# Step sizes of a selective scan: relu, absolute value and 1+e on ScalarE with PSUM buffers, and gate products on 64 rows

### What does this kernel compute?

```python
proj = jnp.einsum('bth,eh->bte', h, inproj_w)
u, gate = (proj[..., :D], proj[..., D:])
...
u = jax.nn.silu(uc + conv_b[None, :, None]).swapaxes(1, 2)
ssm = jnp.einsum('btd,ed->bte', u, xproj_w)
dt_r, Bm, Cm = (ssm[..., :R], ssm[..., R:R + N], ssm[..., R + N:])
dt = jax.nn.softplus(jnp.einsum('btr,dr->btd', dt_r, dtproj_w) + dtproj_b)
A = -jnp.exp(A_log)
y = selective_scan(u, dt, A, Bm, Cm, Dp)
y = y * jax.nn.silu(gate)
```

### What does the change do?

In `project`, ScalarE reads the step-size product from PSUM twice for each half, with the bias added: relu goes to `steps`, the absolute value to `drive`; VectorE no longer handles it. The gate product of half 0 uses rows 0 to 63 of the weights and of `flipped`, that of half 1 rows 64 to 127, where the weights are now repeated in place of zeros. In `softplus`, 1 + e and its logarithm are kept in PSUM, the exponential of a chunk is issued just ahead of the logarithm of the one before it, and VectorE's link between its first two operations is gone; relu and absolute value are not made there any more.

```diff
@@ -436,7 +436,9 @@
                             mm.then_inc(u_sum.sem, 1)
                             pe.wait_ge(g_done.sem, g_done.at(b - 1))
                             for h in range(2):
-                                mm = pe.matmul(g_ps[:, h, 0:T], W(f"in_g{l}", h * P, (h + 1) * P), flipped[:, b, PADL:PADL + T],
+
+                                r = slice(D * h, D * h + D)
+                                mm = pe.matmul(g_ps[:, h, 0:T], W(f"in_g{l}", h * P, (h + 1) * P)[r, :], flipped[r, b, PADL + h:PADL + h + T],
                                                start=True, stop=True)
                             mm.then_inc(g_sum.sem, 1)
                             if follows:
@@ -455,9 +457,17 @@
 
                     @block.scalar
                     def _(act):
-                        for x in (u_done, g_done):
+                        for x in (u_done, g_done, dt_done):
                             act.sem_inc(x.sem, x.buffers)
                         act.activation(decay[:, 0, :], W(f"a_log{l}"), ACT.Exp).then_inc(exps, 1)
+
+                        def step_sizes(b):
+                            act.wait_ge(dt_sum.sem, dt_sum.at(b))
+                            for h in range(2):
+                                act.activation(steps[:, h, b, :], dt_ps[:, h, 0:T], ACT.Relu, bias=W(f"dt_b{l}", h, h + 1))
+                                ins = act.activation(drive[:, h, b, :], dt_ps[:, h, 0:T], ACT.Abs, bias=W(f"dt_b{l}", h, h + 1))
+                            ins.then_inc(dt_done.sem, 1)
+
                         for b in range(0, B):
                             act.wait_ge(u_sum.sem, u_sum.at(b))
                             act.sem_inc(bearer, 1)
@@ -469,6 +479,9 @@
                             for h in range(2):
                                 ins = act.activation(gates[:, h, b, :], g_ps[:, h, 0:T], ACT.Silu)
                             ins.then_inc(g_done.sem, 1)
+                            if b > 0:
+                                step_sizes(b - 1)
+                        step_sizes(B - 1)
 
                     @block.sync
                     def _(sp):
@@ -480,8 +493,7 @@
                     @block.vector
                     def _(dve):
                         chain = Chain(nc, ctx, dve, f"project_chain{l}")
-                        for x in (low_done, dt_done):
-                            dve.sem_inc(x.sem, x.buffers)
+                        dve.sem_inc(low_done.sem, low_done.buffers)
                         for half in range(2):
 
                             ps = slice(half * D, half * D + D)
@@ -495,16 +507,8 @@
                         dve.wait_ge(exps, 1)
                         dve.tensor_scalar(decay[:, 1, :], decay[:, 0, :], -1.0, None, ALU.mult)
 
-                        def step_sizes(b):
-                            dve.wait_ge(dt_sum.sem, dt_sum.at(b))
-                            for h in range(2):
-                                ins = dve.tensor_scalar(steps[:, h, b, :], dt_ps[:, h, 0:T], W(f"dt_b{l}", h, h + 1), None, ALU.add)
-                            ins.then_inc(dt_done.sem, 1)
-
-                        def parts(b, follows):
+                        def parts(b):
                             chain.loop(b, 3)
-                            if follows:
-                                step_sizes(b - 1)
                             dve.wait_ge(low_sum.sem, low_sum.at(b))
                             dve.tensor_copy(low[:, b, :], low_ps[:, 0:T]).then_inc(low_done.sem, 1)
                             dve.wait_ge(low_done.sem, low_done.at(b))
@@ -516,54 +520,56 @@
                             dve.tensor_tensor(bc_parts[64:96, b, :], rest[64:96, :], middle[64:96, :], ALU.subtract)
                             chain.close()
 
-                        parts(0, False)
-                        for b in range(1, B):
-                            parts(b, True)
-                        step_sizes(B - 1)
+                        for b in range(B):
+                            parts(b)
 
             def softplus(l):
-
-
 
                 batches = B // 4
                 with ExitStack() as ctx:
-                    def flat(t):
-                        return t[:, :, :, :].rearrange("p b j d -> p (b j d)")[:, 0:2 * batches * T].rearrange("p (k b t) -> p k b t", k=2, b=batches)
-
-                    one_plus, logs = flat(scratch), flat(normed)
-                    log_ready = ctx.enter_context(nc.semaphore(f"log_ready{l}"))
-                    log_used = ctx.enter_context(nc.semaphore(f"log_used{l}"))
-                    abs_ready = ctx.enter_context(nc.semaphore(f"abs_ready{l}"))
+                    one_plus = ctx.enter_context(nc.psum_tensor(f"one_plus{l}", [P, 2, 2, 512], F32))
+                    logs = ctx.enter_context(nc.psum_tensor(f"logs{l}", [P, 2, 2, 512], F32))
+
+                    def semaphore(n):
+                        return ctx.enter_context(nc.semaphore(f"{n}{l}"))
+
+                    exped, raised, log_ready = semaphore("exped"), semaphore("raised"), semaphore("log_ready")
+                    lost_ready, log_added, steps_ready = semaphore("lost_ready"), semaphore("log_added"), semaphore("steps_ready")
                     block = ctx.enter_context(nc.Block())
                     chunks = [(h, slice(batches * k, batches * k + batches)) for h in range(2) for k in range(4)]
 
                     @block.scalar
                     def _(act):
-                        chain = Chain(nc, ctx, act, f"softplus_chain{l}")
+                        def exp(i):
+                            h, bs = chunks[i]
+                            act.activation(drive[:, h, bs, :], drive[:, h, bs, :], ACT.Exp, scale=-1.0).then_inc(exped, 1)
+
+                        exp(0)
                         for i, (h, bs) in enumerate(chunks):
-                            act.wait_ge(abs_ready, i + 1)
-                            chain.link(act.activation(drive[:, h, bs, :], drive[:, h, bs, :], ACT.Exp, scale=-1.0))
-                        for i, (h, bs) in enumerate(chunks):
+                            act.wait_ge(exped, i + 1)
                             if i > 1:
-                                act.wait_ge(log_used, i - 1)
-                            chain.link(act.activation(one_plus[:, i % 2, :, :], drive[:, h, bs, :], ACT.Identity, bias=1.0))
-                            act.activation(logs[:, i % 2, :, :], one_plus[:, i % 2, :, :], ACT.Ln).then_inc(log_ready, 1)
+                                act.wait_ge(steps_ready, i - 1)
+                            act.activation(one_plus[:, i % 2, :, 0:T], drive[:, h, bs, :], ACT.Identity, bias=1.0).then_inc(raised, 1)
+                            if i + 1 < len(chunks):
+                                exp(i + 1)
+                            act.wait_ge(raised, i + 1)
+                            act.activation(logs[:, i % 2, :, 0:T], one_plus[:, i % 2, :, 0:T], ACT.Ln).then_inc(log_ready, 1)
 
                     @block.vector
                     def _(dve):
-                        chain = Chain(nc, ctx, dve, f"steps_chain{l}")
-                        for h, bs in chunks:
-                            dve.scalar_tensor_tensor(drive[:, h, bs, :], steps[:, h, bs, :], -1.0, steps[:, h, bs, :], ALU.mult, ALU.max).then_inc(abs_ready, 1)
                         for i, (h, bs) in enumerate(chunks):
+                            lost = one_plus[:, i % 2, :, 0:T]
                             dve.wait_ge(log_ready, i + 1)
-                            chain.link(dve.scalar_tensor_tensor(one_plus[:, i % 2, :, :], one_plus[:, i % 2, :, :], 1.0, drive[:, h, bs, :], ALU.subtract, ALU.subtract))
-                            chain.link(dve.scalar_tensor_tensor(steps[:, h, bs, :], steps[:, h, bs, :], 0.0, logs[:, i % 2, :, :], ALU.max, ALU.add))
-                            dve.tensor_tensor(steps[:, h, bs, :], steps[:, h, bs, :], one_plus[:, i % 2, :, :], ALU.subtract).then_inc(log_used, 1)
+                            dve.scalar_tensor_tensor(lost, lost, 1.0, drive[:, h, bs, :], ALU.subtract, ALU.subtract).then_inc(lost_ready, 1)
+                            dve.tensor_tensor(steps[:, h, bs, :], steps[:, h, bs, :], logs[:, i % 2, :, 0:T], ALU.add).then_inc(log_added, 1)
+                            dve.wait_ge(lost_ready, i + 1)
+                            dve.wait_ge(log_added, i + 1)
+                            dve.tensor_tensor(steps[:, h, bs, :], steps[:, h, bs, :], lost, ALU.subtract).then_inc(steps_ready, 1)
 
                     @block.gpsimd
                     def _(pool):
                         for i, (h, bs) in enumerate(chunks):
-                            pool.wait_ge(log_used, i + 1)
+                            pool.wait_ge(steps_ready, i + 1)
                             pool.tensor_tensor(drive[:, h, bs, :], steps[:, h, bs, :], conv_in[:, h, bs, :], ALU.mult)
 
             def scan(l):
@@ -2346,7 +2352,7 @@
         row(f"norm_w{l}", a["L0_attn_norm_w"][l])
```

(2 more changed lines are left out.)

### What does the profiler show before the change?

How to read it: one execution, slowest core, us unless ns; L and a number is a source line. 1 busy time by engine, 2 the same in 40 slices (tenths; PEclk the granted TensorE clock), 3 DMA queues, 4 the chain that set the end, 5 groups by cost and what they waited for, 6 DMA issues and landing times. The chain is left out here.

```text
span 2354.9 us, 28440 instructions
## 1 busy us (share of the span) xinstructions
PE 1689.6 (72%) x10010; PEld 1081.5 (46%) x10010; DVE 1563.1 (66%) x2473; ACT 907.8 (39%) x1686; POOL 765.8 (33%) x623
## 2 busy tenths in 40 slices
PE   3727877772677773756899999932599996957387
PEld 2413444341344341634577777721244445736365
DVE  5689999858999997855355445366666663651445
ACT  3435444434444442222343443311466662320132
POOL 0059888702888883000000000100356660000000
PEclk9959999986899997778799999855799997968689
DMA  3025444400544442000000000000000000000000
GB/s 126 7 52 127 118 114 113 102 5 2 121 116 119 120 114 77 25 1 0 1 2 2 2 2 2 2 0 0 1 1 1 1 1 1 1 3 8 4 1 14
DMA packets 42834, 88.70 MB, mean 38 GB/s; under 512 B 8005, under 2 KB 25669, under 8 KB 42053
## 3 DMA queue, kind: packets, MB, share of 16 engines
q1 hardware_dynamic: 42693, 86.89, 14.2%
HBM read 84.57 MB, written 1.53 MB: 37 GB/s over the span
## 5 line engine op out<-in xcount | busy, mean ns | idle before, releaser
L730 DVE TENSOR_TENSOR_SCAN hidden<-keep,add_ps 128x746 f32<-128x746 f32 x256 | 423.6, 1692 | 4.4 <-ACT add_ps L703 2.5
L698 ACT ACTIVATE keep<-steps,decay 128x744 f32<-128x744 f32 x256 | 234.3, 916 | 242.9 <-DVE hidden L730 242.8
L657 PE MATMUL y_ps<-flipped,early_weights 128*128 128x512 f32 (+3 forms) x512 | 193.0, 500 | 65.6 <-POOL flipped L782 65.6
L1461 DVE TENSOR_REDUCE f_tops<-f_s_ps 128x1 f32<-128x256 f32 (+2 forms) x384 | 134.9, 413 | 139.6 <-PE f_s_ps L1295 139.4
L782 POOL TENSOR_TENSOR flipped<-hidden,c_all 128x746 f32<-128x746 f32 x128 | 209.8, 1639 | 45.6 <-DVE hidden L730 45.5
L1799 POOL TENSOR_SCALAR a_probs<-a_probs,a_inverse 128x373 f32<-128x373 f32 (+1 forms) x128 | 161.5, 1275 | 110.3 <-DVE a_inverse L1958 110.3
L1432 ACT ACTIVATE f_probs<-f_r_ps 128x746 f32<-128x746 f32 (+2 forms) x192 | 109.5, 581 | 192.0 <-PE f_r_ps L1354 192.0
L657 PEld LDWEIGHTS y_ps<-flipped,early_weights 128*128 128x128 f32 x512 | 87.8, 189 | 169.3 <-POOL flipped L782 129.6
L634 PE MATMUL b_ps<-bc_parts,spread 128*128 128x373 bf16 x256 | 65.8, 340 | 110.7 <-DVEq L708 96.7
L1253 POOL TENSOR_TENSOR f_answers<-f_weighted,f_present 128x192 f32<-128x192 f32 x32 | 18.9, 592 | 371.3 <-DVE f_weighted L1504 371.3
L1291 PE MATMUL f_s_ps<-f_k,f_q 64*128 64x128 f32 (+2 forms) x768 | 131.9, 425 | 0.8 <-ACT f_values L1412 0.4
(11 more groups left out here) (363 smaller groups left out, 3654.9 us busy)
## 6 DMA issues: line engine op xcount, KB each, us to landing
c_all<-bc_rows SPq DMA_DIRECT2D x128, 373.0 KB, 3.5
b_half<-bc_rows SPq DMA_DIRECT2D x128, 186.5 KB, 4.0
late_weights<-w SPq DMA_DIRECT2D x1, 3762.5 KB, 12.6
early_weights<-w SPq DMA_DIRECT2D x1, 2165.5 KB, 18.8
rows<-r SPq DMA_DIRECT2D x1, 2128.0 KB, 12.7
x_sb<-x SPq DMA_DIRECT2D x1, 1544.0 KB, 6.3
sel_f<-sel SPq DMA_DIRECT2D x1, 1024.0 KB, 14.2
a_in_line<-a_o SPq DMA_DIRECT2D x64, 11.7 KB
```

The source lines that it names most:

```text
L657: mm = pe.matmul(y_ps[:, h * wide + lo:h * wide + hi], ident, seen[u % 8][:, lo:hi], start=False, stop=(n == NS - 1), skip_group_check=True)
L698: act.activation(both(keep[u % 2])[:, :, 1:T], of_pair(steps, h, c)[:, :, 1:T], ACT.Exp, scale=decay[:, 1, h * NS + n:h * NS + n + 1]).the ...
L730: dve.tensor_tensor_scan(hidden[u % 2], keep[u % 2], add_ps[:, h * wide:(h + 1) * wide], 0.0, ALU.mult, ALU.add)\
L1461: dve.tensor_reduce(tops[g][0:m, qt, col:col + 1], s_ps[0:m, slot(k), 0:w], AX.X, ALU.max, negate=True).then_inc(s_drained, 1)
```

### What were the times without the change?

| | |
|---|---|
| three runs | 2338.89, 2363.18, 2365.59 us; median 2363.18 |
| the profiled execution | 2356.91 us, span 2354.9 us, mean granted TensorE clock 0.864 |
| busy in the span | PE 1689.6 us (72%), VectorE 1563.1 (66%), ScalarE 907.8 (39%), GpSimd 765.8 (33%) |
| `project`, first layer | about 56 to 106 us of the span |
| `softplus`, first layer | 106.43 (ScalarE's table load) to 151.89 us (end of GpSimd's last multiplication) |
| `softplus`, second layer | 545.16 to 590.63 us |
| a ScalarE activation there, 128x746 | 0.81 to 0.85 us |
| a VectorE operation there with GpSimd idle, 128x746 | 0.93 to 0.94 us |
| ScalarE in `project`, a batch | two silu of `u_ps` 1.03 us, two of `g_ps` 0.85 us |

### Did it help?

Faster: a run takes 0.59% less time than it did.

| | before | changed |
|---|---|---|
| 20 runs each | median 2359.93 us (2338.57 to 2367.81) | median 2340.92 us (2332.87 to 2347.70) |
| their mean | 2355.1 us | 2341.3 us |
| the profiled execution, span | 2354.9 us | 2336.8 us |
| mean granted clock in it | 0.864 | 0.868 |
| `softplus`, first layer | 106.43 to 151.89, 45.46 us | 105.87 to 148.60, 42.73 us |

The ratio of the times is 0.9941, 95% interval 0.9916 to 0.9966: the changed kernel is 0.6% faster. The medians differ by 19.0 us, the two profiled spans by 18.1 us, the means by 13.8 us.

What follows compares the result with a forecast made beforehand. TensorE was taken to bound the projection, and ScalarE with its table loads most of the changed softplus. Projection 4.8 less 0.3 plus softplus 2, for two layers, gave 13 us less: 2350 us, range 2318 to 2364.

Steps and rivals of the forecast that it cites:

- Softplus: Softplus stage per layer: from 45.5 to about 43.5 us, 2 us less, with exponential and logarithm alternating.
- The terms given for it: Softplus per layer: ScalarE 24 x 0.84 + 14 x 1.3 = 38.4 us, then the last chunk's 2.9 and 1.8 us.
- The mechanism: Softplus: VectorE's add falls from 2.38 to 0.94 us with one input in PSUM; table loads rise from 2 to 14.
- The gate products: Projection: paired 64-row products overlap, four taking 0.76 us in place of 1.25; 0.6 us saved per batch, 4.8 per layer.
- The last batch's end: Projection: the last batch's four ScalarE activations end some 0.3 us later than VectorE's two adds do now.
- ScalarE's extra activations: Projection: four more activations, about 1.9 us beside 1.9 us now, fit in 5.7 us per batch.
- the forecast rival for a slower end: Projection: relu or absolute value switches tables every batch, 2.6 us more on ScalarE; 3 us lost per layer, 2376 us; chance unstated.
- The sum: Both layers: 2 x (4.8 - 0.3 + 2) = 13 us saved by projection and softplus, giving 2350 us.

### Why was the prediction right on the time, and only half on its reasons?

The prediction was 2350 us (2318 to 2364), a gain of 13 us from the two changed stages of the two layers. The median fell from 2359.93 to 2340.92 us, the ratio is 0.9941 (0.9916 to 0.9966). By the means, 2355.1 and 2341.3 us, the gain is 13.8 us. That this comes so near to 13 is in part luck: the changed stages gave about 8 us, and the rest comes from a term that the prediction did not have.

**The cause.** The changed stages gave about 8 us, by their parts in the two traces (8.1 from the second batch of each projection on): 5.4 us come from softplus, 45.46 to 42.73 us in the first layer and much the same in the second, and 2.7 us from the projection, where the gate products gave 0.23 us per batch and the last batch ended later. What the times fell by beyond that, 11 us by the medians and 6 by the means, goes with TensorE's granted clock. In the two profiled executions it lies in stages that the change does not touch: behind the mixer the same 8034 matrix records kept TensorE busy for 1063.7 us instead of 1080.1 us, with 399 us instead of 437 us at the lower level (1.2 GHz), while the other engines were equally busy, and that stretch took 14.2 us less; some 4 us of it were lost again ahead of it, 3.0 of them in the second scan, which met more of the lower clock. Why the changed kernel meets less of it on the whole is open.

**Softplus was forecast at 43.5 us and took 42.73.** The terms given for it, 38.4 us for ScalarE and 2.9 and 1.8 us for the last chunk, add up to 43.1. Two of them were off and nearly cancel: ScalarE was done after 36.9 us, and what followed took 5.9. The mechanism came out as forecast. VectorE's add, with one input in PSUM, fell from 2.38 to 0.92 us, and GpSimd's multiplication from 2.38 to 1.75 us. In the changed kernel the two no longer overlap, so this by itself does not show that they are free of each other; with all exponentials made first they overlap and took 0.92 and 1.76 us. But exponential and logarithm alternate and each switch loads a table: 14 loads of 1.28 us per layer instead of 2. ScalarE then sets a pace of 4.93 us per chunk, and VectorE waits 2.1 us of each for its logarithm. With all exponentials made first, and nothing else altered, a chunk took 2.72 us, the stage 33.75 us, and the kernel 2324.48 us, 16.4 us less than the changed kernel. So 9.0 of the 11.7 us per layer that this order gains over the kernel before are lost to the table loads of the alternation.
The Trainium skill (ScalarE: Activation LUTs, "Table sets: the hidden batching unit") says to batch activations by table set; the 9.0 us per layer between the two orders agree. The same section lists a set that holds both exp and ln, so that one load would do; by that, the alternation would have cost nothing, and the kernel would have come out near the 2324 us of the grouped order, an estimate. In this kernel's trace a load stands at every change between the two, and the measurement decides.

**The gate products were forecast to save 0.6 us per batch and saved 0.23.** This step failed in size. The two 64-row products do run at the same time: the four records hold TensorE for 0.82 us instead of 1.25. The prediction took its price from a stretch where 64-row products follow one another. Here they stand between 128-row products, and the trace shows the weight load idle for 0.53 us at both changes, with the first product starting together with its load: 0.10 us is lost ahead of the gate, 0.11 us behind it, and the four records need 0.82 us where two slots of 0.313 us, a quarter of the 1.25, would be 0.63, so another 0.19 is lost. These 0.40 us are what the forecast left out. With the gate products back on 128 rows the batch went from 6.03 to 6.26 us and the kernel to 2342.97 us, 2.1 us more.
The Trainium skill (TensorE: Matmul & The Clock Gate, "Part 3: Packing small matmuls — row/col tiling") says that products on different row groups run concurrently; the 0.82 us for four records, against 1.25 on 128 rows, agree.

**The last batch's end** was forecast 0.3 us later: from the last low-rank copy to softplus's table load it went from 4.24 to 4.60 us. Most of this lies ahead of the last four activations: the last step-size product began 0.85 us after the start of that copy in place of 0.60, as it waited for ScalarE to finish reading the product before it. Otherwise ScalarE's extra activations fitted in beside the projection, and relu and absolute value needed no table load, so the forecast rival for a slower end did not occur.

**The sum** of 13 us was thus too high by 5: the projections gave 6.4 us less than forecast and softplus 1.4 more. TensorE's clock, which the prediction put at nothing, gave about as much as was missing by the means, and more by the medians. At an equal mean clock the two kernels are close: in the series that ran the changed kernel a second time, two executions before and three changed at 0.868 average 2345.1 and 2340.9 us, one before and three changed at 0.869 took 2344.3 and 2340.8. What differs is how often an execution gets that clock: the median was 0.859 before and 0.868 changed, and 14 of 23 executions lay above 2360 us before, none of 12 changed.

That the start of the later stages decides this is a guess that the runs make likely and do not show. With 16.5 us of fills by VectorE between the mixer and the rest the changed kernel took 29.6 us more by the medians, but 21.8 by the means, in executions that scatter over 30 us. With 8.4 us of fills the changed kernel took 11.7 us more, and the kernel before 1.8 us less (12.9 and 2.6 us more by the means); no rule by which the start decides the clock follows from these runs, and each kernel also differs from one execution to the next. Nor do the fills move the start alone: with 16.5 us of them TensorE stood idle for 51.3 us ahead of these stages instead of 34.8.

### What carries over to other kernels?

Before two activation functions are interleaved, look in the trace for a table load between them: an order that overlaps better can lose to one that switches once, here 42.73 against 33.75 us. Price a packed product at its place in the sequence and not from a run of its own kind, since the two changes of row split in a batch cost 0.40 of the 0.63 us here. And when a kernel moves by under 1%, compare TensorE's busy time in the stages that were not touched before the whole difference is put down to the change.

### What did the runs show of the hardware that was not expected?

TensorE's granted clock makes one program's executions differ by more than this change is worth: the kernel before took 2347 us at a mean clock of 0.868 and 2368 us at 0.857 on one chip. The stages behind the mixer, left as they were, took 1402.0 us in the profiled execution of the changed kernel, and with extra fills by VectorE ahead of them 1419.7 us in one (16.5 us of fills) and 1398.6 us in another (8.4 us); the former is one of the slowest and the latter the fastest of its 12 executions, so how much of this the fills did is open. And a run of eight exponentials of 128x746 took 5.82 us, 0.73 us each, where one alone is 0.82 us long, and 6.82 us in the kernel before, which links each to the next.
